# Gathering expert rows as fp16 halves, 64 at a time, and turning them with an fp16 matmul

## The chip, the cores and the metric

The kernel runs on one core of one Trainium2 chip. The metric is the device time of one execution in microseconds; several executions are taken and their median counts. The profile is of one more execution. The engines go by their names in the profile: PE (TensorE, with PEld for its weight loads), DVE (VectorE), ACT (ScalarE), POOL (GpSimd) and SP (SyncE, which issues transfers only).

## The reference

4096 tokens of 1024 numbers go through a gated cross attention and then through a mixture of experts with one shared expert:

```python
x = x + tanh(g_xattn[0]) * xattn(layernorm(x), ctx, ctx, ...)
x = x + tanh(g_ffn[0]) * ffn(layernorm(x), ...)

def ffn(x, w_gate, w_shared_up, w_shared_down, w_up, w_down):   # TOPK = 6, CAP = 512, E = 64
    su = x @ w_shared_up; y_s, g_s = split(su, 2)
    shared = silu(g_s) * y_s @ w_shared_down
    scores = sigmoid(x @ w_gate); idx = top_k(scores, TOPK)
    w = scores[idx] / scores[idx].sum()
    x_disp[e, pos] = x[token]                  # up to 512 rows for each expert, in token order
    up = x_disp[e] @ w_up[e]; g, v = split(up, 2)      # 1024 -> 2 x 128
    out[e] = silu(g) * v @ w_down[e]                   # 128 -> 1024
    return shared + (out of a token's 6 experts * w).sum()
```

All arrays are fp32. The kernel gets near fp32 precision out of fp16 matmuls by splitting each operand in a high and a low half and adding three products.

## The kernel before

The program has three stages: attention (to about 1150 us), a routing stage over 32 tiles of 128 tokens (to about 1780 us), and the expert stage over 64 experts (to the end). All engines run programs written by hand, each in its own fixed order, tied by semaphores; nothing is scheduled by a planner.

In the routing stage a tile's output projection is summed up by DVE, normalised to `yn` (L1514), split into `yw` (high half by ACT, L1464, low half by DVE, L1644), and turned by a transposing DMA to `yt`. SP's `pass_on` issues two transfers for a tile: first the fp32 rows `yn` to `rows_dram` once they are normalised (L1280), later, once the low half is there, the transposing DMA (L1288). PE's `gate` (L1757) needs the turned tile. DVE's `route` and `place` find six experts and a position for each token, and POOL's `scatter` (L1348) writes token number and weight into a table in DRAM, 6 indirect DMAs of 128 entries. The last seven tiles are held: their shared expert is put off to the handover, where it fills PE while the first expert's rows are gathered.

In the expert stage up to 512 rows of an expert are handled as four tiles of 128 (`TPE = 4`). For each expert `e`:

- POOL's `gather` makes integer indices (L1943) and issues four indirect DMAs (L1947), 128 rows of 4 KB each, into `rows[e % 2]`, two experts ahead. Rows with no token are left out by the bounds check, which is why `rows` is zeroed once by DVE (L2116).
- PE's `turn` (L2184) turns a tile by eight fp32 transposes of 128x128 into the PSUM tile `eturn_ps`; ACT writes the high half `ext_hi` from it (L2031), DVE the low half `ext_lo` (L2094). Only one such PSUM tile exists in the loop, so turn k+1 waits for `ext_lo` of turn k.
- PE's `up_half` (L2193 to L2195) multiplies with the up weights, in four groups of twelve; one turn of the next expert stands ahead of each group. `down_tile` (L2210 to L2212) multiplies with the down weights of the expert before, four tiles of six.
- ACT and DVE write the two halves of `outs` from `edown_ps` (L2071, L2164), and POOL's `add` issues four indirect DMAs that add those rows to `out` in DRAM (L1980).
- SP loads the fp32 weights two experts ahead (L1909, L1912); ACT and DVE split them (`ew_hi` L2018, `ew_lo` L2088).

In a step POOL's order is: gather for expert e+2, then weights, then add for expert e-1. DVE's order is: for each k the subtraction of turn k, with the split of the up weights behind turn 1 and the split of the down weights behind turn 2, then the hidden activations, then the four `outs`.

Of the kernel before, what the change touches and what calls it, by code (L numbers as in the profile page):

```python
# [166 lines left out]
def attention_phase(nc, ctx, persistent, gains, wq_wo, x, ctx_t, w_qkv, b_qkv, b_v, w_o, v_dram, attn_dram):  # L167
# [107 lines left out]
    probs_zeroed = sem("probs_zeroed")  # L275
# [183 lines left out]
    def gpsimd_program(pool, early):  # L459
# [70 lines left out]
        def step(b, proj, attend, more):  # L530
            if proj and attend and b.register is None and b.base == 1:

                pool.wait_ge(w_lo_made, by_dve(CHUNKS))
                pool.memset(late[:, 2:4], 0.0).then_inc(probs_zeroed, 1)
# [23 lines left out]
    def scalar_program(act, early):  # L558
# [114 lines left out]
        def step(b, proj, attend, more):  # L673
            if proj and not opening(b):
                split_ctx(b)
            for n in range(CHUNKS):
# [11 lines left out]
                if attend:  # L688
                    for i in due(n, TURNED):
                        if b.register is None and b.base == 1 and i == 0:  # L690
                            act.wait_ge(probs_zeroed, 1)
# [361 lines left out]
def routing_phase(nc, ctx, persistent, attention, wo, x, b_o, w_gate, w_shared_up, w_shared_down, attn_dram, rows_dram,  # L1053
# [94 lines left out]
    row_landed = sem("row_landed")  # L1148
    bo_made = sem("bo_made")
    empty_made = sem("empty_made")  # L1150
    table_cleared = sem("table_cleared")
# [28 lines left out]
    held_stored = sem("held_stored")  # L1180
# [40 lines left out]
    def sync_program(sp):  # L1221
# [34 lines left out]
        def early(n):  # L1256
            if n == QKC + 1:
                load(Step(0))
                sp.dma_start(bo_row[:], b_o.to_broadcast([P, D])).then_inc(row_landed, 16)
# [10 lines left out]
        def clear():  # L1270
# [3 lines left out]
                         empty[:].rearrange("p c o -> p (c o)")).then_inc(table_cleared, 16)  # L1274
# [16 lines left out]
        def store_held():  # L1291

            for n in range(NT - HELD, NT):
                sp.wait_ge(result_made, n + 1)
                sp.dma_start(out[n * P:(n + 1) * P, :], y_of(Step(n))).then_inc(held_stored, 16)
# [26 lines left out]
    def gpsimd_program(pool):  # L1322
# [68 lines left out]
        def step(t, up, down):  # L1391
# [9 lines left out]
            if down:  # L1401
                if t.base == 2:
                    pool.wait_ge(table_cleared, 16)
                if t.base >= 4:
                    advance(t.plus(-4))
                scatter(t.plus(-2))

# [5 lines left out]
    def scalar_program(act):  # L1413
# [11 lines left out]
        def early(n):  # L1425
            if n == QKC + 4:
                split_attn(Step(0))
            if n == QKC + 5:
                act.wait_ge(row_landed, 16)
# [30 lines left out]
        def split_y(t):  # L1460
            act.wait_ge(y_normed, t.times(1, 1))

# [39 lines left out]
    def vector_program(dve):  # L1502
# [5 lines left out]
        def norm(t):  # L1508
            par = t.base % 2

            dve.wait_ge(rows_stored[par], t.half().times(16))
# [288 lines left out]
    made = {"o_made": o_made, "y_made": y_made, "y_turned": y_turned, "rows_stored": rows_stored,  # L1800
# [5 lines left out]
def expert_phase(nc, ctx, persistent, routing, w_up, w_down, rows_dram, table_dram, out):  # L1806
# [19 lines left out]
    xt_lo = [at(215968, "ext_lo0", [P, KC, CAP], F16), at(107168, "ext_lo1", [P, KC, CAP], F16)]  # L1826
# [7 lines left out]
    rows = [at(199584, "rows0", [P, TPE, D], F32), at(66208, "rows1", [P, TPE, D], F32)]  # L1834
# [3 lines left out]
    index = at(226208, "index", [P, 2, TPE], I32)  # L1838
# [26 lines left out]
    w_lo_made = [sem(f"w_lo_made{part}") for part in (UP, DOWN)]  # L1865
    turned = sem("turned")
# [33 lines left out]
    def sync_program(sp):  # L1900
        store_held = programs[0](sp)

        def load_w(e):
# [5 lines left out]
            sp.dma_start(w_in[:, par, 0:WU].rearrange("p (k n) -> p k n", k=KC),  # L1909
# [412 lines left out]
```

## Time and profile before

| | us |
|---|---|
| median of 3 executions | 3045.82 |
| lowest, highest | 3044.21, 3048.99 |
| span of the profiled execution | 3044.9 |
| two expert steps in the loop | 38.17 |
| PE busy in them | 38.17 |
| DVE, ACT, POOL busy in them | 26.13, 21.44, 24.82 |

The profile's page gives busy times for the whole span, the span in 40 slices, and the chain of work that ended last. Busy shares are means over stages with different limits, so for a stage one looks at a stretch of its own. In a timeline each row has a start, a duration, the engine, the line, the operation, the tiles written and read, and in brackets the idle time of the engine ahead of it with what ended it. A matmul's duration there is its latency; consecutive matmuls overlap, so the time that one takes is the distance between the starts. For a POOL indirect DMA the duration is the making of its descriptors, not the transfer.

### The profile page before, as it was taken

To read this page: it belongs to the slowest core of one execution; us is meant where nothing else is said; L and a number is where in the kernel's file an instruction comes from. 1 tells how busy PE (TensorE), PEld (TensorE's weight loads), DVE (VectorE), ACT (ScalarE), POOL (GpSimd) and SP (SyncE) were. 2 spreads that over 40 slices of the span, in tenths; PEclk is the share of its full clock that TensorE was granted. 3 is DMA by queue.
4 is the path that set the end of the run, shared out by engine and by line. 5 is a ranking of instruction groups with operands and counts; after the bars stand their busy time and mean duration, and the time that the engine had idled before them with its cause. 6 is when DMAs were issued, how large, how long until landed. Compare 5 with 4: busy or idle time off the path is not lost.

```text
span 3044.9 us, 62706 instructions
## 1 busy us (share of the span) xinstructions
PE 2974.3 (98%) x21264; PEld 1807.1 (59%) x21264; DVE 2203.3 (72%) x3786; ACT 1359.9 (45%) x2201; POOL 1391.1 (46%) x1325
## 2 busy tenths in 40 slices
PE   8999999999999998999999899999999999999997
PEld 6777777777777764444444445555555555555553
DVE  7777777777777777777777666666666666666664
ACT  7444444444444453111111135555555555555553
POOL 4222222222222213555555736666666666666664
PEclk9999999999999999999999999999999999999998
DMA  6334333333333345444444548999999999999995
GB/s 235 101 88 110 100 88 85 88 85 88 91 90 99 91 139 158 137 138 138 138 138 137 147 154 218 235 249 254 236 245 248 243 243 255 254 262 258 256 259 116
DMA packets 428881, 509.81 MB, mean 167 GB/s; under 512 B 234447, under 2 KB 332751, under 8 KB 428705
## 3 DMA queue, kind: packets, MB, share of 16 engines
q1 hardware_dynamic: 348832, 305.97, 33.8%
q0 software_dynamic: 79872, 201.48, 28.9%
q8 instruction: 112, 1.84, 0.3%
q14 instruction: 65, 0.52, 0.1%
HBM read 340.27 MB, written 201.79 MB: 178 GB/s over the span
## 4 chain that ended last, share of the span: by engine, by line
PE 93%; DVE 2%; issue 1%; DMA 1%; POOL 1%; ACT 1%; another core or an unknown queue 0%; ACTq 0%; POOLq 0%; SPq 0%; DVEq 0%
PE eturn_ps L2184 7%; PE proj_ps L922 7%; PE proj_ps L924 7%; PE proj_ps L923 7%; PE proj_ps L968 4%; PE v_ps L2194 4%; PE v_ps L2195 4%; PE g_ps L2194 4%; PE g_ps L2195 4%; PE g_ps L2193 4%; PE v_ps L2193 4%; PE edown_ps L2212 4%; PE edown_ps L2211 4%; PE edown_ps L2210 4%; PE proj_ps L969 4%; PE proj_ps L970 4%
## 5 line engine op out<-in xcount | busy, mean ns | idle before, releaser
L1980 POOL DMA_INDIRECT out<-outs,target x256 | 402.1, 1571 | 314.5 <-ACT outs L2071 255.5
L2094 DVE TENSOR_TENSOR ext_lo<-eturn_ps,ext_hi 128x1024 f16<-128x1024 f32 x254 | 311.2, 1225 | 254.9 <-ACT ext_hi L2031 249.4
L1947 POOL DMA_INDIRECT rows<-rows_dram,index x256 | 357.0, 1395 | 118.4 <-POOL index L1943 59.6
L2031 ACT ACTIVATE ext_hi<-eturn_ps 128x1024 f16<-128x1024 f32 x254 | 260.3, 1025 | 212.5 <-PE eturn_ps L2184 153.6
L922 PE MATMUL proj_ps<-ct_hi,wk_wv_hi 128*128 128x256 f16 x1008 | 275.8, 274 | 9.1 <-DVE wk_wv_lo L763 9.1
L2071 ACT ACTIVATE outs<-edown_ps,weight 128x512 f32<-128x512 f32 x256 | 176.1, 688 | 232.0 <-PE edown_ps L2212 222.5
L922 PE MATMUL proj_ps<-xt,wq_wo_hi 128*128 128x256 f16 x1008 | 275.5, 273 | 2.2 <-issue 1.2
L924 PE MATMUL proj_ps<-ct_hi,wk_wv_lo 128*128 128x256 f16 x1008 | 275.7, 273 | 0.0
L923 PE MATMUL proj_ps<-ct_lo,wk_wv_hi 128*128 128x256 f16 x1008 | 275.7, 273 | 0.0
L923 PE MATMUL proj_ps<-xt,wq_wo_hi 128*128 128x256 f16 x1008 | 275.3, 273 | 0.0
L924 PE MATMUL proj_ps<-xt,wq_wo_lo 128*128 128x256 f16 x1008 | 275.2, 273 | 0.0
L2164 DVE TENSOR_SCALAR outs<-edown_ps,weight 128x512 f32<-128x512 f32 x256 | 192.2, 751 | 112.0 <-PE edown_ps L2212 103.7
L2184 PE MATMUL eturn_ps<-ident,rows 128*128 128x128 f32 x2032 | 265.9, 274 | 1.1 <-issue 1.1
L2184 PEld LDWEIGHTS eturn_ps<-ident,rows 128*128 128x128 f32 x2032 | 222.6, 141 | 69.6 <-DVE ext_lo L2094 48.2
L589 ACT ACTIVATE whole<-proj_ps,bias 64x128 f32<-64x128 f32 x504 | 181.2, 360 | 170.8 <-PE proj_ps L924 164.6
L1348 POOL DMA_INDIRECT table_dram<-record,entry x192 | 208.9, 1088 | 82.8 <-issue 50.4
L499 POOL TENSOR_TENSOR sc<-sc,neg_max 128x256 f32<-128x256 f32 x64 | 40.2, 629 | 442.0 <-DVE neg_max L783 442.0
L2088 DVE SCALAR_TENSOR_TENSOR ew_lo<-ew_in,ew_hi 128x2048 f16<-128x2048 f32 (+1 forms) x128 | 223.8, 1749 | 0.3 <-ACT ew_hi L2018 0.3
L737 DVE TENSOR_SCALAR whole<-proj_ps,bias 64x128 f32<-64x128 f32 x496 | 176.7, 356 | 63.3 <-PE proj_ps L924 51.3
L2210 PE MATMUL edown_ps<-ew_hi,h_hi 128*128 128x512 f16 x512 | 194.5, 380 | 3.5 <-ACT outs L2071 3.5
L1700 PE MATMUL o_ps<-wq_wo_hi,at_hi 128*128 128x512 f16 x512 | 195.7, 382 | 1.8 <-DVE y_held L1630 1.1
L1701 PE MATMUL o_ps<-wq_wo_lo,at_hi 128*128 128x512 f16 x512 | 195.8, 382 | 0.0
(253 smaller groups left out, 7350.2 us busy)
## 6 DMA issues: line engine op xcount, KB each, us to landing
ew_in<-w_up SPq DMA_DIRECT2D x64, 1024.0 KB
ew_in<-w_down SPq DMA_DIRECT2D x64, 512.0 KB
x_in<-x SPq DMA_DIRECT2D x16, 1024.0 KB, 6.0
v_dram<-vt SPq DMA_DIRECT2D x64, 256.0 KB, 2.1
late<-v_dram SPq DMA_DIRECT2D x32, 512.0 KB, 7.7
attn_dram<-attn SPq DMA_DIRECT2D x64, 256.0 KB, 2.0
a_in<-attn_dram SPq DMA_DIRECT2D x32, 512.0 KB, 4.1
rx_in<-x SPq DMA_DIRECT2D x32, 512.0 KB, 4.3
```

The source lines that it names most:

```text
L922: pe.matmul(out, wh, hi[:, k, :], start=(k == 0), stop=False)
L923: pe.matmul(out, wh, lo[:, k, :], start=False, stop=False)
L924: last = pe.matmul(out, wl, hi[:, k, :], start=False, stop=(k == KC - 1))
L1947: pool.indirect_dma_start(out=rows[par][:, k, :], out_offset=None, in_=rows_dram, in_offset=bass.IndirectOffsetOnAxis(ap=index[:, par, k:k ...
L1980: pool.indirect_dma_start(out=out, out_offset=bass.IndirectOffsetOnAxis(ap=target[:, k:k + 1], axis=0), in_=outs[:, k, :], in_offset=None, ...
L2031: act.activation(xt_hi[e.base % 2][:, :, k * P:(k + 1) * P], turned_ps(e, k), ACT.Copy).then_inc(xt_hi_made, 1)
L2094: dve.tensor_tensor(xt_lo[e.base % 2][:, :, cols], turned_ps(e, k), xt_hi[e.base % 2][:, :, cols], ALU.subtract).then_inc(xt_lo_made, 1)
L2184: last = pe.transpose(turned_ps(e, k)[:, c, :], rows[par][:, k, c * P:(c + 1) * P], ident[:])
L2193: pe.matmul(out, wh, xt_hi[par][:, c, :], start=(c == 0), stop=False)
L2194: pe.matmul(out, wh, xt_lo[par][:, c, :], start=False, stop=False)
L2195: last = pe.matmul(out, wl, xt_hi[par][:, c, :], start=False, stop=(c == KC - 1))
L2210: pe.matmul(to, hh, w_hi[:, par, cols], start=True, stop=False)
```

## The change

The rows go to DRAM as fp16: `rows_dram` has for each token the high half and the low half side by side, 2 x 1024 fp16, stored from `yw`. The store therefore comes after the low half and right before the transposing DMA in SP's `pass_on`; ACT's `split_y` takes over the wait for the store two tiles ago from DVE's `norm`.

A tile of 128 rows is gathered by two indirect DMAs of 64 rows, both into partitions 0 to 63, side by side in the free dimension: `rows[par][k]` is [128, 2, 2048] fp16. DVE's new `move` then copies the low halves of partitions 0 to 63 to the place of the high halves in partitions 64 to 127. The eight fp32 transposes become 16 fp16 matmuls: the stationary operand is a 128x128 block of `rows` (64 high halves over 64 low halves), the moving one `squares`, two 64x64 identities one over the other, so that the product is the turned sum of both. The table is loaded a second time, in halves of 64 rows, for the indices.

The up weights come from the host in the order [expert, p, chunk, column], so that a partition's 8 KB are contiguous. The zeroing of `rows` is spread: three memsets of 64x2048 go to POOL in the held tiles (`late`), five to DVE in the handover. Some semaphores are joined; the SBUF places of `rows`, `xt_lo` and `index` change.

```diff
 def pass_on(s):
-    sp.wait_ge(y_normed, s.times(1, 1))
-    sp.sem_inc(apart, 1)
-    sp.dma_start(rows_dram[bass.ds(s.times(P), P), :], yn[:, s.base % 2]
-                 ).then_inc(rows_stored[s.base % 2], 16)
     sp.wait_ge(y_lo_made, s.times(1, 1))
     sp.sem_inc(apart, 1)
+    sp.dma_start(rows_dram[bass.ds(s.times(P), P), :], yw[:, s.base % 2].rearrange("p w d -> p (w d)")
+                 ).then_inc(rows_stored[s.base % 2], 16)
     sp.wait_ge(up_made, min(s.base, NT - HELD) if is_held(s) else s.times(1))
...
 # POOL, end of a routing step
+            if is_held(t):
+                late(t.base - (NT - HELD))
...
+        def late(q):
+            if q < 3:
+                pool.memset(rows[0][q][0:P // 2].rearrange("p h d -> p (h d)").bitcast(F32), 0.0
+                            ).then_inc(routed["consts_made"], 1)
+            if q == 3:
+                pool.tensor_tensor(squares[:], ident[:, 0:P // 2], ident[:, P // 2:P], ALU.add
+                                   ).then_inc(routed["consts_made"], 1)
...
 # SP
-            sp.dma_start(w_in[:, par, 0:WU].rearrange("p (k n) -> p k n", k=KC),
-                         w_up[bass.ds(e.times(D), D), :].rearrange("(k p) n -> p k n", p=P)
-                         ).then_inc(w_landed[UP][par], 16)
+            sp.dma_start(w_in[:, par, 0:WU],
+                         w_up[bass.ds(e.times(P), P), :]).then_inc(w_landed[UP][par], 16)
...
 # POOL gather
-            pool.tensor_copy(index[:, par, :], table[:, bass.ds(e.times(TPE), TPE), 0]).then_inc(index_made, 1)
+            pool.tensor_copy(index[:, par], halves[:, :, bass.ds(e.times(TPE), TPE), 0]).then_inc(index_made, 1)
...
             for k in range(TPE):
-                pool.indirect_dma_start(
-                    out=rows[par][:, k, :], out_offset=None, in_=rows_dram,
-                    in_offset=bass.IndirectOffsetOnAxis(ap=index[:, par, k:k + 1], axis=0),
-                    bounds_check=N - 1, oob_is_err=False).then_inc(gathered[par][k], 16)
+                if e.register is None and e.base == 1:
+                    pool.wait_ge(rows_zeroed, k + 2)
+                for h in range(2):
+                    pool.indirect_dma_start(
+                        out=rows[par][k][0:P // 2, h, :], out_offset=None, in_=rows_dram,
+                        in_offset=bass.IndirectOffsetOnAxis(ap=index[:, par, h, k:k + 1], axis=0),
+                        bounds_check=N - 1, oob_is_err=False).then_inc(gathered[par][k], 16)
...
 # DVE
+        def move(e, k):
+            par = e.base % 2
+            dve.wait_ge(gathered[par][k], e.half().times(32, 32))
+            dve.tensor_copy(rows[par][k][P // 2:P, :, 0:D], rows[par][k][0:P // 2, :, D:2 * D]).then_inc(lo_moved, 1)
...
             for k in range(TPE):
                 if up and more(e, 1):
+                    if k < TPE - 1:
+                        move(e.plus(1), k + 1)
                     turn(e.plus(1), k)
...
                     if k == 0:
                         dve.wait_ge(weight_made, s.times(1, 1))
+                    if up and k == 2 and more(e, 2):
+                        move(e.plus(2), 0)
                     dve.wait_ge(rows_added[k], s.times(16))
...
 # PE turn
-            pe.wait_ge(gathered[par][k], e.half().times(16, 16))
+            pe.wait_ge(lo_moved, e.times(TPE, k + 1))
...
             for c in range(KC):
-                last = pe.transpose(turned_ps(e, k)[:, c, :], rows[par][:, k, c * P:(c + 1) * P], ident[:])
+                for h in range(2):
+                    last = pe.matmul(turned_ps(e, k)[:, c, h * P // 2:(h + 1) * P // 2],
+                                     rows[par][k][:, h, c * P:(c + 1) * P], squares[:], start=True, stop=True)
...
-        "w_up": a[f + "w_up"].reshape(E * D, 2 * HR),
+        "w_up": a[f + "w_up"].reshape(E, KC, P, 2 * HR).transpose(0, 2, 1, 3).reshape(E * P, KC * 2 * HR),
```

On POOL, at the head of an expert step in the loop, there stand before (rows named ISA and REGISTER_ALU are waits and counters):

```order
L1943 COPY index<-table 128x4
L1944 ISA
L1947 DMA rows_140<-rows_dram,index 128x1024 x4
L1955 REGISTER_ALU
L1959 ISA
L1959 COPY weight<-table 128x4
L1970 ISA
L1972 ISA
L1972 COPY target<-table 128x4
L1973 REGISTER_ALU
L1976 REGISTER_ALU
L1980 DMA out<-outs,target 4096x1024
```

and after the change, at the same place:

```order
L1956 COPY index<-halves 64x8
L1957 ISA
L1963 DMA rows_0_140<-rows_dram,index 64x2048 x2
L1963 DMA rows_1_141<-rows_dram,index 64x2048 x2
L1963 DMA rows_2_142<-rows_dram,index 64x2048 x2
L1963 DMA rows_3_143<-rows_dram,index 64x2048 x2
L1971 REGISTER_ALU
L1975 ISA
L1975 COPY weight<-table 128x4
L1987 REGISTER_ALU
L1989 ISA
L1989 COPY target<-table 128x4
```

One indirect DMA of 128 rows for each of four tiles has become two of 64 rows for each, ahead of the same copies of weight and target and the adds behind them.

On DVE, at the head of an expert step in the loop, before (`ext_lo` are the subtractions of the turns, `ew_lo` the splits of the weights):

```order
L2094 TENSOR_TENSOR ext_lo_134<-eturn_ps,ext_hi_132 128x8x128
L2092 REGISTER_ALU
L2094 TENSOR_TENSOR ext_lo_134<-eturn_ps,ext_hi_132 128x8x128
L2087 ISA
L2088 SCALAR_TENSOR_TENSOR ew_lo<-ew_in,ew_hi 128x2048
L2092 REGISTER_ALU
L2094 TENSOR_TENSOR ext_lo_134<-eturn_ps,ext_hi_132 128x8x128
L2150 REGISTER_ALU
L2152 SCALAR_TENSOR_TENSOR egated<-g_ps,egsig 128x512
L2088 SCALAR_TENSOR_TENSOR ew_lo<-ew_in,ew_hi 128x1024
L2092 REGISTER_ALU
L2094 TENSOR_TENSOR ext_lo_134<-eturn_ps,ext_hi_132 128x8x128
```

and after:

```order
L2148 COPY rows_1_145<-rows_1_145 64x2x1024
L2109 ISA
L2111 TENSOR_TENSOR ext_lo_134<-eturn_ps,ext_hi_132 128x8x128
L2148 COPY rows_2_146<-rows_2_146 64x2x1024
L2109 REGISTER_ALU
L2111 TENSOR_TENSOR ext_lo_134<-eturn_ps,ext_hi_132 128x8x128
L2104 ISA
L2105 SCALAR_TENSOR_TENSOR ew_lo<-ew_in,ew_hi 128x2048
L2148 COPY rows_3_147<-rows_3_147 64x2x1024
L2109 REGISTER_ALU
L2111 TENSOR_TENSOR ext_lo_134<-eturn_ps,ext_hi_132 128x8x128
L2193 REGISTER_ALU
```

A copy of the next tile's low halves now stands ahead of each subtraction, the last of them between the split of the up weights and the third subtraction; the fourth copy stands among the `outs` further down.

## Rows read from the trace of the kernel before

**Rows 1.** The page: span, busy time (share) and instructions, and the chain by engine.

```profile
span 3044.9 us, 62706 instructions
...
PE 2974.3 (98%) x21264; PEld 1807.1 (59%) x21264; DVE 2203.3 (72%) x3786; ACT 1359.9 (45%) x2201; POOL 1391.1 (46%) x1325
...
PE 93%; DVE 2%; issue 1%; DMA 1%; POOL 1%; ACT 1%; another core or an unknown queue 0%; ACTq 0%; POOLq 0%; SPq 0%; DVEq 0%
```

**Rows 2.** Windows: length, busy time by engine, granted clock, DMA share, GB/s; two expert steps.

```profile
2411.63:2449.80 38.17, 38.17 (x210) 20.85 (x210) 26.13 (x26) 21.44 (x25) 24.82 (x22) 1.00 0.93 242
```

**Rows 3.** Timeline of PE, one expert step: start, duration, engine, line, operation.

```profile
2408.01 1.04 PE L2184 MATMUL eturn_ps<-ident,rows 128*128 128x128 f32 x8
2408.88 0.38 PE L2193 MATMUL g_ps<-ext_hi,ew_hi 128*128 128x512 f16 x1
...
2411.50 1.09 PE L2184 MATMUL eturn_ps<-ident,rows 128*128 128x128 f32 x8
...
2418.27 0.38 PE L2195 MATMUL v_ps<-ext_hi,ew_lo 128*128 128x512 f16 x1
2418.48 1.04 PE L2184 MATMUL eturn_ps<-ident,rows 128*128 128x128 f32 x8
```

**Rows 4.** Timeline of PE: first gate matmul of a tile, and what follows its 32.

```profile
1705.74 0.20 PE L1757 MATMUL gate_pos_ps<-wg_hi,yt_held 128*128 128x64 f16 x1 [1.54 <-DMA yt_held<-yw]
...
1706.68 0.38 PE L1700 MATMUL o_ps<-wq_wo_hi,at_hi 128*128 128x512 f16 x1
```

**Rows 5.** Timeline of POOL, one expert step.

```profile
2406.09 1.62 POOL L1980 DMA_INDIRECT out<-outs,target  x1 [3.91 <-ACT outs L2071]
...
2411.76 1.54 POOL L1980 DMA_INDIRECT out<-outs,target  x1 [0.30 <-issue]
...
2414.44 1.08 POOL L1947 DMA_INDIRECT rows<-rows_dram,index  x1 [0.94 <-POOL index L1943]
2415.83 2.18 POOL L1947 DMA_INDIRECT rows<-rows_dram,index  x1 [0.31 <-issue]
2418.31 1.00 POOL L1947 DMA_INDIRECT rows<-rows_dram,index  x1 [0.30 <-issue]
2419.62 1.37 POOL L1947 DMA_INDIRECT rows<-rows_dram,index  x1 [0.30 <-issue]
...
2421.13 0.18 POOL L1972 CAST target<-table 128x4 int32 x1
2425.22 1.62 POOL L1980 DMA_INDIRECT out<-outs,target  x1 [3.91 <-ACT outs L2071]
```

**Rows 6.** Timeline of DVE in the same step.

```profile
2414.83 2.28 DVE L2088 SCALAR_TENSOR_TENSOR ew_lo<-ew_in,ew_hi 128x2048 f16<-128x2048 f32 x1
2417.15 1.23 DVE L2094 TENSOR_TENSOR ext_lo<-eturn_ps,ext_hi 128x1024 f16<-128x1024 f32 x1
...
2418.89 1.22 DVE L2088 SCALAR_TENSOR_TENSOR ew_lo<-ew_in,ew_hi 128x1024 f16<-128x1024 f32 x1
```

**Rows 7.** Timeline of POOL and groups by line of DVE: a scatter, the normalising.

```profile
1517.99 0.97 POOL L1348 DMA_INDIRECT table_dram<-record,entry  x1 [0.30 <-issue]
...
L1514 DVE TENSOR_SCALAR yn<-y,rmoments,rrstd 128x1024 f32<-128x1024 f32 x27 | 21.7, 804 | 0.2 <-POOL rrstd L1337 0.2
```

**Rows 8.** Held tiles: waits of PE (1640:1900), timeline of SP, a memset of POOL.

```profile
PE gate_pos_ps L1757 <- DMA yt_held<-yw: 8.4, 4, 4.1
...
1711.25 0.34 SPq L1280 DMA_DIRECT2D rows_dram<-yn  x1
1713.68 2.42 SPq L1288 DMA_TRANSPOSE yt_held<-yw  x1
...
L534 POOL MEMSET late<- 128x2048 f32 x1 | 1.8, 1806 | 0.0
```

**Rows 9.** Timeline of POOL in the handover: the fourth gather of expert 0.

```profile
1779.31 5.12 POOL L1947 DMA_INDIRECT rows<-rows_dram,index  x1 [0.31 <-issue]
```

**Rows 10.** DMA queues, two expert steps (2411:2449): packets, MB, share of 16 engines.

```profile
q0 software_dynamic: 2292, 6.06, 69.5%
```

More of the change, by code:

```diff
@@ L533, in step @@
                 pool.wait_ge(w_lo_made, by_dve(CHUNKS))
-                pool.memset(late[:, 2:4], 0.0).then_inc(probs_zeroed, 1)
+                pool.memset(late[:, 2:4], 0.0).then_inc(consts_made, 1)
             if proj and not opening(b):
@@ L1179, in routing_phase @@
     out_stored = [sem(f"out_stored{i}") for i in range(2)]
-    held_stored = sem("held_stored")
+    held_stored = [sem(f"held_stored{i}") for i in range(2)]
     counted = sem("counted")
@@ L1294, in store_held @@
                 sp.wait_ge(result_made, n + 1)
-                sp.dma_start(out[n * P:(n + 1) * P, :], y_of(Step(n))).then_inc(held_stored, 16)
+                sp.dma_start(out[n * P:(n + 1) * P, :], y_of(Step(n))).then_inc(held_stored[n >= NT - HELD + 4], 16)
         def step(t, up, down):
@@ L1320, in sync_program, with gpsimd_program @@
         return store_held
-    def gpsimd_program(pool):
+    def gpsimd_program(pool, late):
         def add_bias(t):
@@ L1461, in split_y @@
             act.wait_ge(y_normed, t.times(1, 1))
+            act.sem_inc(apart, 1)
+            act.wait_ge(rows_stored[t.base % 2], t.half().times(16))
+            act.sem_inc(apart, 1)
             act.wait_ge(y_turned, t.times(16, -16))
@@ L1832, in expert_phase @@
     h_lo = at(123552, "h_lo", [P, 2, CAP], F16)
-    rows = [at(199584, "rows0", [P, TPE, D], F32), at(66208, "rows1", [P, TPE, D], F32)]
+    ROWS_AT = ((199584, 207776, 215968, 154272), (74400, 133792, 141984, 191392))
+    rows = [[at(place, f"rows{i}_{k}", [P, 2, 2 * D], F16) for k, place in enumerate(ROWS_AT[i])] for i in range(2)]
+    halves = at(94880, "halves", [P // 2, 2, E * TPE, 2], F32)
     outs = at(175008, "outs", [P, TPE, D], F32)
     table = at(224160, "table", [P, E * TPE, 2], F32)
-    index = at(226208, "index", [P, 2, TPE], I32)
+    index = at(226304, "index", [P // 2, 2, 2, TPE], I32)
+    squares = at(226368, "squares", [P, P // 2], F16)
     target = at(226240, "target", [P, TPE], I32)
@@ L1931, in gpsimd_program @@
     def gpsimd_program(pool):
-        programs[1](pool)
+        def late(q):
[5 more added lines that the diff above has]
+                                   ).then_inc(routed["consts_made"], 1)
+        programs[1](pool, late)
         def gather(e):
@@ L1938, in gather @@
             for k in range(TPE):
-                pool.wait_ge(gathered[par][k], e.half().times(16))
+                pool.wait_ge(gathered[par][k], e.half().times(32))
                 pool.sem_inc(apart, 1)
@@ L1967, in add @@
                     pool.wait_ge(routed["out_stored"][par], 16 * ((NT - HELD + 1 - par) // 2))
-                pool.wait_ge(routed["held_stored"], 16 * HELD)
+                for i, stored in enumerate((4, HELD - 4)):
+                    pool.wait_ge(routed["held_stored"][i], 16 * stored)
             for k in range(TPE):
@@ L2108, in split_h, with clear_rows @@
                               ).then_inc(h_lo_made, 1)
-        def clear_rows(par):
-            if par == 1:
+        def clear_rows(par, k):
+            if (par, k) == (0, 3):
+                for r in range(2):
+                    dve.wait_ge(routed["out_stored"][r], 16 * ((NT - HELD + 1 - r) // 2))
+            if (par, k) == (1, 0):
                 dve.wait_ge(routed["y_turned"], 16 * NT)
@@ L2170, in step @@
                 split_h(e)
+                move(e.plus(2), 0)
         steps(dve, first, step)
```

49 lines of the change are left out of this document (32 added, 17 removed).

## The prediction

> **What bounds the kernel now.** I read the page's first and fourth parts, then single stretches. TensorE is busy 98% of a span of 3044.9 us and the chain that ended last is 93% PE [rows 1]. Then I asked where the change works: the 64 expert steps, from about 1800 us to the end. Two steps are one turn of the loop. That stretch is 38.17 us long, PE is busy in all of it at a granted clock of 1.00, and no PE idle stands in it, so one expert costs 19.08 us and PE alone sets that [rows 2]. VectorE has 26.13 us of work in it, 13.07 per expert; POOL 24.82 without the gaps between its instructions; the 16 DMA engines are busy 0.93 [rows 2].
>
> Inside a step each group of eight fp32 transposes holds PE for 0.87 us (2408.01 to 2408.88), and twelve up matmuls follow (2408.88 to 2411.50, 2.62); a 512-column matmul is 0.21 to 0.22 apart from the next [rows 3]. The step is 4 x 0.87 of turning and the rest up and down matmuls.
>
> The reader should then look at who has little room behind PE. POOL: from the first add of one expert (2406.09) to the first of the next (2425.22) are 19.13 us, and 3.91 of them are the only idle stretch, ended by the outs that PE's down matmuls give. So POOL occupies 15.22 us per expert: four adds, the index, four gathers, two small copies [rows 5]. VectorE has a tight spot too: the subtraction of the third turn starts at 2417.15, right when the splitting of the up weights (2414.83, 2.28 long) ends, itself ends at 2418.38, and PE starts the fourth turn at 2418.48 [rows 3, 6]. There is no slack between the two.
>
> **The change, part by part.**
>
> *The turn on PE.* Eight fp32 transposes become 16 fp16 matmuls with a 128x128 stationary and 64 moving columns. The same form stands in this trace: the 32 gate matmuls, each with its own weight load, run from 1705.74 to 1706.68 [rows 4]. That is 0.94 for 32, so 0.47 for 16. Gain 0.87 - 0.47 = 0.40 per turn, 1.60 per expert; PE alone would need 17.5 us. PE is the path now, so all of it counts until something else is late.
>
> *The copy on VectorE.* Four copies per expert of 64 x 2 x 1024 fp16 are new, each queued ahead of a subtraction in VectorE's order. No row shows a 16-bit copy. Nearest by bytes: the normalising row moves 1024 fp32, the same 4096 bytes per partition, in 0.80 [rows 7]; by elements the 2048-element split, 2.28 [rows 6]. I take 0.80, because both are one-source instructions between SBUF and SBUF, and keep 2.28 as the bad end; the good end is 0.4 (half the 0.80, since elements are half as wide). With 0.80 VectorE has 13.07 + 3.2 = 16.3 us of work, less than 17.5. But at the tight spot the copy for the fourth turn stands between the split and the third subtraction. With the shorter turns PE wants its fourth turn 3 x (0.47 + 2.62) = 9.27 us after its first. The split began 3.33 after the second turn (2411.50 to 2414.83); that is 2.93 with a turn 0.40 shorter, so it begins at 3.09 + 2.93 = 6.02, ends at 8.30, copy to 9.10, subtraction (1.23) to 10.33. PE waits about 1.1 of the 1.6 us won. This chain gives 19.08 - 1.60 + 1.06, about 18.6 us per expert; the bounds of the copy make it 18.2 to 20.0.
>
> *The gathers on POOL.* Four gathers of 128 rows become eight of 64. POOL's instructions stand 0.30 apart. An unhindered gather costs 1.00 (2418.31); the two at 2415.83 and 2419.62 took 2.18 and 1.37 [rows 5]. Those ended 0.90 and 0.88 after the two splits of VectorE ended at 2417.11 and 2420.11 [rows 6]: the gather stood while VectorE held something it needs, 1.18 + 0.37 = 1.55 us per expert. What does a gather of 64 rows cost? No row has fewer than 128. An 8-byte scatter of 128 rows takes 0.97 [rows 7], a 4 KB gather 1.00, so bytes do not matter. An accumulating add of 128 rows takes 1.54 to 1.62 [rows 5], 0.55 more for one more access per row. If the gather holds one such share, halving the rows saves 0.28 and leaves 0.72. Bounds: 0.50 (all of it per row) and 1.00 (none of it). I take 0.72.
>
> POOL per expert: 15.22 less the 6.55 of the four gathers (2414.44 to 2420.99) is 8.67. Then 8 x (0.72 + 0.30) = 8.16, the 1.55 of waits that stay, and waits for the four new copies, between 0 and 4 x 0.80; I take half, 1.6, as POOL then is nearly always about to start something. Sum 19.98. From the bounds: 8.67 + 6.40 + 1.55 = 16.6, and 8.67 + 10.40 + 1.55 + 3.2 = 23.8. At 20.0 POOL no longer hides behind PE: it becomes the bound, 0.9 us per expert above before. Who waits then: the adds come late, the outs of the next expert wait for them, and PE's down matmuls wait for the outs.
>
> A rule speaks against halving the rows: the Trainium skill, DMA: Bandwidth & Descriptors, section Anatomy of one DMA, calls descriptor generation on this path small, with many descriptors to be had before the cost grows; by it a gather of 64 rows would stay near 1.00 and POOL's sum would be 22.2. No row here has fewer than 128 rows, so nothing shows it.
>
> *Weights contiguous.* Rows of 1 KB become 8 KB. PE has no idle time in the stretch [rows 2], so no load of weights is late now, and this is nothing on the path; it lightens DMA.
>
> *Ahead of the experts.* The rows are now stored right before the transposing DMA in SP's queue; before, the store went 2.43 us earlier (1711.25, 1713.68). In the last seven tiles the gate waited for turned tiles four times, 8.4 us in all [rows 8]. I price 0.3 to 2.4 us for each of seven, 1 us taken: 7. Three memsets of 64x2048 go to POOL in these tiles; a 128x2048 one took 1.81 [rows 8]; 0 to 5.4, 3 taken. In the handover, expert 0 has twice the gathers beside five memsets and copies; one gather stood 5.12 us there [rows 9], so 0 to 5, 0 taken as the held tiles' matmuls cover it. Sum +10, bounds 2 to 27.
>
> **The sum.** The span is 3044.9 and the median 3045.82, so 1 us lies around it. 60 steps have gathers and adds together: 60 x (20.0 - 19.08) = 55, plus 10, on 3045.8: 3110 us.
>
> **The rivals.**
> - *PE keeps its gain* (faster): gathers of 64 rows cost little over 0.50, the copies do not hold POOL, and the copy takes about 0.4 or finds a gap. Then 17.5 to 17.9 us: 62 x -1.5 + 10 gives about 2963. For it: POOL's lower bound is 16.6. Against: the tight spot on VectorE. Decides at a gather below 0.5.
> - *VectorE's order sets the step* (faster, little): POOL fits, the tight spot gives 18.6: 62 x -0.5 + 10, about 3025. It needs a gather below about 0.57.
> - *The gather costs the same for 64 rows* (slower, much): 8.67 + 8 x 1.30 + 1.55 + 1.6 = 22.2 us, about 3243.
> - *The copy is slow*: at 2.28 VectorE has 13.07 + 9.1 = 22.2 us of work, about 3243.
> - *The DMA engines become the bound*: they are busy 0.93 x 19.08 = 17.7 us per expert, and the software queue has 69.5% of them, 13.3 us [rows 10]. If gathers into 64 partitions took twice their time and are a quarter of that, 17.7 + 3.3 = 21.0, about 3171. The Trainium skill, SBUF — State Buffer, section Door 1, says that partitions 0 to 63 reach only half of the ports; no row here shows it. Against: the share also passes 1.0 in some stretches, so it counts overlapping packets.
> - *No change*: POOL's and VectorE's sums meet at 18.9 to 19.0 and the 10 us ahead eat the rest.
>
> **How the numbers follow.** POOL bound near 20 (19.3 to 21.3, 3070 to 3190): 0.42. Gather price fixed 0.12, slow copy 0.05, DMA 0.08. VectorE's order 0.14, full gain 0.12, no change 0.07. A difference under 0.2% (6 us) cannot be told from none here. Faster 0.26, same 0.07, slower 0.67. The range leaves out the full gain below and most of the highest cases above: 2995 to 3240. The likeliest case's own range is 3070 to 3190.
>
> **What would show it.** Right: POOL's idle stretch before the first add is gone; gathers 0.6 to 0.8 and eight of them; PE has idle time that ends with outs or ext_lo; the turn's 16 matmuls take 0.47; the loop is about 40 us for two experts. Wrong: gathers near 0.5 or below and POOL still idle before the adds, PE without idle time and a loop near 35 to 37 us. If the copies show over 2 us each the price of the copy is wrong; if PE waits for gathered rows, DMA is.

## The result

The changed kernel takes 3225.86 us (median of 4 executions), the kernel before, on the same chip, 3045.11 (4): a ratio of 1.0593, 95% interval 1.0576 to 1.0609, 181 us slower. Slower was forecast, but by 65 us.

The page of the changed kernel first: span, busy times, the chain by engine, and the groups of POOL's two indirect DMAs and of the copy. They answer to [rows 1].

```profile
span 3227.8 us, 67784 instructions
...
PE 2949.0 (91%) x23312; PEld 1718.6 (53%) x23312; DVE 2385.6 (74%) x4045; ACT 1356.9 (42%) x2201; POOL 1664.6 (52%) x1585
...
PE 55%; DMA 14%; issue 12%; DVE 8%; POOL 8%; ACT 1%; POOLq 1%; DVEq 0%; SPq 0%; ACTq 0%
...
L1963 POOL DMA_INDIRECT rows<-rows_dram,index x512 | 568.9, 1111 | 200.8 <-issue 130.1
L1997 POOL DMA_INDIRECT out<-outs,target x256 | 432.4, 1689 | 156.0 <-issue 62.4
...
L2148 DVE COPY rows<-rows 64x2048 f16<-64x2048 f16 x256 | 178.6, 698 | 209.2 <-DMA rows<-rows_dram,index 203.9
```

PE has done less work (2949.0 against 2974.3 us, although in part at a lower clock) in a longer span: 91% busy instead of 98%. 45% of the chain is not PE any more. The 512 gathers took 1111 ns each in the mean.

Windows (columns as in [rows 2]): two expert steps, then two stretches inside the second of the timelines below, then 1000 us of the loop:

```profile
2416.21:2460.51 44.30, 37.88 (x278) 18.52 (x276) 31.54 (x34) 21.42 (x24) 33.98 (x31) 0.96 0.97 222
2508.00:2513.50 5.50, 5.43 (x28) 2.51 (x29) 4.01 (x3) 1.02 (x1) 4.26 (x4) 0.51 0.83 155
2513.70:2524.90 11.20, 11.20 (x81) 5.53 (x80) 8.40 (x11) 6.35 (x9) 9.06 (x10) 1.00 0.77 213
1900.00:2900.00 1000.00, 847.43 (x6191) 409.99 (x6190) 720.35 (x774) 485.95 (x547) 760.64 (x687) 0.95 0.95 215
```

This pair of experts takes 44.30 us instead of 38.17, and PE is idle for 6.42 of them. POOL's timeline over one expert, the answer to [rows 5]:

```profile
2416.21 1.58 POOL L1997 DMA_INDIRECT out<-outs,target  x1 [1.17 <-DVE outs L2209]
2418.10 1.90 POOL L1997 DMA_INDIRECT out<-outs,target  x1 [0.31 <-issue]
...
2423.34 0.57 POOL L1956 CAST index<-halves 64x8 int32 x1
2424.85 2.87 POOL L1963 DMA_INDIRECT rows<-rows_dram,index  x1 [0.94 <-POOL index L1956]
2428.02 0.96 POOL L1963 DMA_INDIRECT rows<-rows_dram,index  x1 [0.30 <-issue]
...
2435.50 0.94 POOL L1963 DMA_INDIRECT rows<-rows_dram,index  x1 [0.31 <-issue]
2436.45 0.58 POOL L1975 COPY weight<-table 128x4 f32 x1
2436.99 0.18 POOL L1989 CAST target<-table 128x4 int32 x1
2438.35 1.58 POOL L1997 DMA_INDIRECT out<-outs,target  x1 [1.18 <-DVE outs L2209]
```

POOL is never free. The eight gathers stand from 2424.85 to 2436.44, 0.94 each where nothing holds them, 0.30 apart. The idle stretch ahead of the first add is 1.17 us at one of the two experts shown and 1.18 at the other. I read it not as waiting for outs, as its label says, but as what lies between the cast of `target` and the DMA that reads it; the runs with early casts below test that. One expert: 22.14 us. Over the 1000 us POOL is busy 0.76, or 16.4 us of the 21.60 that one expert takes in the mean; the gaps of its order (ten of 0.30, 0.94 and 1.17) are another 5.1, so hardly anything is left.

PE, one stretch where it waits (answer to [rows 3]):

```profile
2503.74 0.38 PE L2245 MATMUL g_ps<-ext_hi,ew_lo 128*128 128x512 f16 x1
2508.07 1.01 PE L2233 MATMUL eturn_ps<-squares,rows 128*128 128x64 f16 x16 [3.95 <-DVE ext_lo L2111]
2508.89 0.61 PE L2243 MATMUL g_ps<-ext_hi,ew_hi 128*128 128x512 f16 x1
2509.30 0.63 PE L2244 MATMUL g_ps<-ext_lo,ew_hi 128*128 128x512 f16 x1
...
2513.70 0.63 PE L2233 MATMUL eturn_ps<-squares,rows 128*128 128x64 f16 x16
2514.17 0.38 PE L2243 MATMUL v_ps<-ext_hi,ew_hi 128*128 128x512 f16 x1
```

The undisturbed turn takes 0.47 (2513.70 to 2514.17), as forecast. But PE stood still for 3.95 us ahead of the second turn, and the up matmuls after it are 0.43 apart instead of 0.22: the granted clock from 2508.0 to 2513.5 was 0.51, which is the lower of the two levels, 1.2 GHz, and 1.00 again from 2513.7. The wait for `ext_lo` leads back to VectorE, whose copy waits for the gathered rows (waits of 1900:3180, us in total, times, longest). Its instance in this stretch, from VectorE's timeline, stands in the last line:

```profile
DVE rows L2148 <- DMA rows<-rows_dram,index: 197.5, 87, 8.2
PE eturn_ps L2233 <- DVE ext_lo L2111: 146.9, 95, 4.2
...
2505.98 0.69 DVE L2148 COPY rows<-rows 64x2048 f16<-64x2048 f16 x1 [3.96 <-DMA rows<-rows_dram,index]
```

### The profile page after: what moved, and what is told of

It reads as the page before. It is cut to its first block, busy times and chain, and to the rows that moved or that the text cites. A ratio compares the mean times of both kernels' runs of the same rounds, so it can differ in the third digit from the quotient of the medians.

```text
span 3227.8 us, 67784 instructions
## 1 busy us (share of the span) xinstructions
PE 2949.0 (91%) x23312; PEld 1718.6 (53%) x23312; DVE 2385.6 (74%) x4045; ACT 1356.9 (42%) x2201; POOL 1664.6 (52%) x1585
## 4 chain that ended last, share of the span: by engine, by line
PE 55%; DMA 14%; issue 12%; DVE 8%; POOL 8%; ACT 1%; POOLq 1%; DVEq 0%; SPq 0%; ACTq 0%
DMA rows<-rows_dram,index 7%; PE proj_ps L921 7%; PE proj_ps L922 7%; PE proj_ps L923 7%; DMA out<-outs,target 4%; POOL out L1997 3%; PE proj_ps L967 3%; POOL rows L1963 3%; PE proj_ps L968 3%; PE proj_ps L969 3%; PE o_ps L1700 3%; PE o_ps L1701 3%; PE o_ps L1702 3%; DMA ew_in<-w_up 3%; DVE ew_lo L2105 2%
## 5 line engine op out<-in xcount | busy, mean ns | idle before, releaser
L1963 POOL DMA_INDIRECT rows<-rows_dram,index x512 | 568.9, 1111 | 200.8 <-issue 130.1
L1997 POOL DMA_INDIRECT out<-outs,target x256 | 432.4, 1689 | 156.0 <-issue 62.4
L2233 PE MATMUL eturn_ps<-squares,rows 128*128 128x64 f16 x4064 | 167.8, 197 | 207.2 <-DVE ext_lo L2111 151.4
L2148 DVE COPY rows<-rows 64x2048 f16<-64x2048 f16 x256 | 178.6, 698 | 209.2 <-DMA rows<-rows_dram,index 203.9
L2233 PEld LDWEIGHTS eturn_ps<-squares,rows 128*128 128x128 f16 x4064 | 148.8, 100 | 306.4 <-issue 236.2
L2035 ACT ACTIVATE ew_hi<-ew_in 128x2048 f16<-128x2048 f32 (+1 forms) x128 | 189.3, 1479 | 57.3 <-DMA ew_in<-w_up 57.2
L2243 PE MATMUL g_ps<-ext_hi,ew_hi 128*128 128x512 f16 x512 | 212.1, 414 | 0.0
```

Source lines behind the costliest of these rows:

```text
L1963: pool.indirect_dma_start(out=rows[par][k][0:P // 2, h, :], out_offset=None, in_=rows_dram, in_offset=bass.IndirectOffsetOnAxis(ap=index[: ...
L1997: pool.indirect_dma_start(out=out, out_offset=bass.IndirectOffsetOnAxis(ap=target[:, k:k + 1], axis=0), in_=outs[:, k, :], in_offset=None, ...
L2035: act.activation(w_hi[w], w_in[w], ACT.Copy, scale=SCALE).then_inc(w_hi_made[part], 1)
L2233: last = pe.matmul(turned_ps(e, k)[:, c, h * P // 2:(h + 1) * P // 2], rows[par][k][:, h, c * P:(c + 1) * P], squares[:], start=True, stop ...
L2243: pe.matmul(out, wh, xt_hi[par][:, c, :], start=(c == 0), stop=False)
```

## Experiments

Four theories stand against each other. **POOL**: an indirect DMA costs POOL nearly the same for 64 rows as for 128; eight per expert make POOL the bound, and late rows, waiting copies and the lower clock follow from that. **DMA**: rows that go to 64 partitions keep the DMA engines busy for longer and land late. **Copy**: the copies in VectorE's order, with their waits, cost the step its gain. **Weights**: the new layout of the up weights hurts. Times are medians with the ratio to the kernel before on the same chip. The time per expert is worked out from the groups of the adds: from the first add's start to the last one's, less three adds of one expert (5.6 us), over 63.

| kernel | us | ratio (95%) | us per expert |
|---|---|---|---|
| before | 3045 | 1 | 18.95 |
| changed | 3226 | 1.0593 (1.0576 to 1.0609) | 21.60 |
| before, eight gathers | 3201 | 1.0522 (1.0502 to 1.0543) | 21.26 |
| changed, four gathers of 8 KB | 3158 | 1.0378 (1.0359 to 1.0397) | 20.68 |
| changed, half rows, no copies | 3233 | 1.0621 (1.0581 to 1.0662) | 21.84 |
| changed, small copies | 3208 | 1.0535 (1.0510 to 1.0560) | 21.45 |
| before, weights contiguous | 3044 | 0.9992 (0.9982 to 1.0001) | 18.95 |
| changed, weights as before | 3228 | 1.0599 (1.0581 to 1.0616) | 21.58 |
| four gathers, all partitions, no copies | 2972 | 0.9758 (0.9742 to 0.9775) | 17.72 |
| the same with the copies | 3044 | 0.9997 (0.9987 to 1.0006) | 18.74 |
| changed, early casts | 3158 | 1.0386 (1.0361 to 1.0410) | 20.45 |
| half rows, no copies, early casts | 3148 | 1.0330 (1.0313 to 1.0347) | 20.51 |
| two tiles fp16, early casts | 3016 | 0.9900 (0.9883 to 0.9916) | 18.40 |
| three tiles fp16, early casts | 3011 | 0.9882 (0.9865 to 0.9898) | 18.27 |

### The kernel before with eight gathers

```diff
+for h in range(2):
     pool.indirect_dma_start(
-        out=rows[par][:, k, :], ..., in_offset=...(ap=index[:, par, k:k + 1], axis=0), ...)
+        out=rows[par][h * P // 2:(h + 1) * P // 2, k, :], ..., in_offset=...(ap=half_index[:, par, h, k:k + 1], axis=0), ...)
```

> The kernel before with each gather of 128 fp32 rows made as two of 64 rows of 4 KB, one into partitions 0 to 63 and one into 64 to 127; nothing else is changed, there are no copies and the turn stays fp32. POOL theory (an indirect DMA costs POOL the same for 64 rows as for 128, and eight of them make POOL the bound): POOL per expert 8.67 + 8 x 1.24 + 1.55 = 20.1 us instead of PE's 19.08, so 60 x 1.1 = 63 us more, near 3110; if POOL is the whole of the loss of the changed kernel, 3190 to 3230. DMA theory (the rows land late since they go to 64 partitions) and copy theory (the copy in VectorE's order waits for the landing): both parts are absent here, so under 3070, POOL's idle stretch of 3.91 us taking nearly all of it.

Measured: 3200.77, 156 of the 181 us, with no copy and the fp32 turn. POOL's timeline over one expert:

```profile
2419.08 1.58 POOL L1985 DMA_INDIRECT out<-outs,target  x1 [1.17 <-issue]
...
2425.68 1.38 POOL L1947 CAST half_index<-halves 64x8 int32 x1
2428.00 0.99 POOL L1952 DMA_INDIRECT rows<-rows_dram,half_index  x1 [0.94 <-POOL half_index L1947]
...
2437.33 0.94 POOL L1952 DMA_INDIRECT rows<-rows_dram,half_index  x1 [0.30 <-issue]
...
2439.77 1.58 POOL L1985 DMA_INDIRECT out<-outs,target  x1 [1.17 <-issue]
```

The same picture: no free time, gathers of 0.94, the fixed 1.17, and 20.69 us for this expert. The count of the gathers makes POOL full here too. It costs more than the 3110 that I worked out, because that sum lacked the 1.17: with it the 20.1 us per expert become 21.3, and 21.26 were measured. A limit of this run: each gather here goes to 64 partitions as well, so it does not exclude the DMA theory by itself; the run with half rows below does.

### Four gathers of 8 KB, half rows without copies, small copies

```diff
 # four gathers of 8 KB
-for h in range(2): ... out=rows[par][k][0:P // 2, h, :], in_=rows_dram
+out=rows[par][k][0:P // 2].rearrange("p h d -> p (h d)"), in_=rows_dram.rearrange("(n w) d -> n (w d)", w=2)
...
 # half rows, no copies: index 2 * token for partitions 0 to 63, 2 * token + 1 for 64 to 127
-out=rows[par][k][0:P // 2, h, :], in_=rows_dram
+out=rows[par][k][:, h, 0:D], in_=rows_dram.rearrange("n (w d) -> (n w) d", w=2)
...
 # small copies
-dve.tensor_copy(rows[par][k][P // 2:P, :, 0:D], rows[par][k][0:P // 2, :, D:2 * D])
+dve.tensor_copy(rows[par][k][P // 2:P, :, 0:16], rows[par][k][0:P // 2, :, D:D + 16])
```

> The changed kernel with four gathers per expert instead of eight: each takes 64 rows of 8 KB (pairs of neighbouring tokens, so not the expert's own rows) into the same 64 partitions. Bytes, partitions, copies and fp16 turns stay; POOL issues four indirect DMAs less. POOL theory: POOL falls back to some 15 to 16 us, PE or VectorE's order sets the step at 17.5 to 18.6, so 2970 to 3050. DMA theory and copy theory: the landing and the copies are as before, so 3180 to 3240.

> The changed kernel with eight gathers per expert, each of 128 half rows of 2 KB into all 128 partitions (high halves to 0 to 63, low halves to 64 to 127), so that VectorE's copies fall away; the fp16 turn stays. POOL theory: POOL still issues eight, 20.1 us or a little more, so 3100 to 3150 at most without the copies' hold on it, and PE's idle time ends with outs or ext_lo for late adds. DMA theory (64 partitions) and copy theory: both causes are gone, so PE keeps its gain, 2960 to 3030.

> The changed kernel with VectorE's copies cut to 16 of 1024 columns of each half (most low halves are left out of the sum); every wait and the order stay. Theory that the copy's own time matters (4 x 0.69 = 2.8 us of VectorE per expert, and the hold on POOL): 62 x 1 to 2.8, so 3050 to 3165. POOL theory and DMA theory: at most the hold on POOL goes, within 40 us of the changed kernel, 3185 to 3226. If the copy hurts by its wait for the landing and not by its work: the same, 3190 to 3226.

Measured: 3157.77, 3233.42, 3208.24. The run with four gathers contradicts the plain POOL theory: 68 us less, but far above 3050. Its POOL waits again ahead of the first add:

```profile
2413.68 1.68 POOL L1997 DMA_INDIRECT out<-outs,target  x1 [3.46 <-ACT outs L2090]
```

Its DMA share is 1.01. Windows of 1900:2900 of this run and of the run with half rows, with the DMA share in the last column but one:

```profile
1900.00:2900.00 1000.00, 881.02 (x6503) 426.82 (x6502) 754.77 (x813) 508.95 (x575) 614.00 (x528) 0.97 1.01 233
```

```profile
1900.00:2900.00 1000.00, 844.58 (x6122) 405.24 (x6120) 583.78 (x585) 476.67 (x541) 766.91 (x677) 0.94 0.80 213
```

The share times the time per expert is the DMA engines' time for one expert: 1.01 x 20.68 = 20.9 us with 64 partitions; 0.80 x 21.84 = 17.5 with nearly the same bytes (4.7 MB per expert instead of 4.8) spread over 128. In the changed kernel it is 0.95 x 21.60 = 20.5. A share near 1 is no proof by itself (further down a run has 0.98 with PE 99% busy), but it points to a second bound just under POOL's, and the run with copies below tests it. The run with half rows shows the other side: the DMA engines have room, no copy is there, and it is as slow as the changed kernel. Eight gathers are enough by themselves; here the adds are slower too (1973 ns in the mean, 1689 in the changed kernel). The run lies 83 us over the span that I had given it under POOL theory (3100 to 3150), which again lacked the 1.17 and these slower adds. The copies' own work is worth 18 us at most (the run with small copies also zeroes all 128 partitions of `rows`), as POOL theory had it (the run came out inside its span, 3185 to 3226). That span nearly coincides with the one for a copy that hurts by its wait (3190 to 3226), so this run does not separate the two; the half rows, as slow without any copy, do.

### The weights' layout

```diff
-w_in[:, par, 0:WU].rearrange("p (k n) -> p k n", k=KC), w_up[bass.ds(e.times(D), D), :].rearrange("(k p) n -> p k n", p=P)
+w_in[:, par, 0:WU], w_up[bass.ds(e.times(P), P), :]
```

The kernel before with this edit alone, and the changed kernel without it.

> The kernel before with the up weights in contiguous 8 KB rows for a partition, nothing else. PE sets the step and has no idle time there, so a landing that comes earlier gives nothing: 3038 to 3052. If the long rows kept the gathers and adds waiting on the DMA engines, over 3060.

> The changed kernel with the up weights in rows of 1 KB as before, nothing else. POOL theory (POOL is busy from end to end at 22.1 us per expert): the layout stands beside POOL and changes little, 3210 to 3250. If the new wait of the weights' split for the up weights (57 us in 40 times in the changed kernel) came from the layout and held the step, 3150 to 3200. DMA theory (the DMA engines are a second bound close below): slower, over 3250.

Measured: 3044.01 (0.9992) and 3227.72 (within 2 us of the changed kernel). The layout is worth nothing in either. The wait for `w_up` that is new in the changed kernel does not come from it: with the old layout that wait is longer (from 1900 to 2900 127.2 us in 44 times, against 28.9 in 27), and the whole takes the same time.

### Four gathers into all partitions, without and with the copies

```diff
+out=rows[par][k][:, 0, :], in_=rows_dram, in_offset=...(ap=whole[:, par, k:k + 1], axis=0)   # 128 rows of 4 KB
...
 # with the copies
+dve.tensor_copy(rows[par][k][P // 2:P, 1, :], rows[par][k][0:P // 2, 0, :])
```

> The changed kernel with four gathers per expert of 128 rows of 4 KB into all 128 partitions, no copies, and the fp16 turn of 16 matmuls with 64 columns kept (it mixes the wrong rows, so the sum is not the expert's). Theory of two bounds (POOL by the count of indirect DMAs, under it the DMA engines by the 64 partitions): both are gone, POOL needs 16.4, the DMA engines some 17 (0.77 x 22 in the run with half rows), PE 17.5; 2960 to 3010. If the step is held by something else that the fp16 turn brings (VectorE's order, TensorE's clock after idle time), 3030 or more.

> The version with four gathers of 128 rows of 4 KB into all partitions and the 64-column turn (2972), with VectorE's four copies of 64 x 2048 fp16 per expert put back where the changed kernel has them, with their waits for the landing (what they copy is not used; the rows are still the wrong ones). It differs from the version with four gathers of 64 rows of 8 KB (3158) in the partitions and the row length alone. If the copies in VectorE's order are what holds that one, 3120 to 3160; if the DMA engines with 64 partitions are, the copies cost what my order for VectorE gave, 18.2 to 18.6 us per expert and so 3000 to 3030, or nothing, 2975.

Measured: 2972.05 and 3043.98. Without the copies PE keeps its gain: 17.72 us per expert, where I had worked out 17.5. The window 2000:2800, and POOL's wait ahead of an add:

```profile
2000.00:2800.00 800.00, 792.97 (x6104) 390.06 (x6101) 582.56 (x584) 476.66 (x540) 571.12 (x494) 1.00 0.98 267
```

```profile
2404.86 1.61 POOL L1999 DMA_INDIRECT out<-outs,target  x1 [2.15 <-ACT outs L2094]
```

PE is busy 99% at a granted clock of 1.00, and POOL waits 2.15 us for outs. With the copies the whole gain is gone: 18.74 us per expert. In VectorE's timeline of that run the split, a copy and the subtraction stand back to back, and PE's turn (second fence) waits for the subtraction:

```profile
2401.01 2.28 DVE L2105 SCALAR_TENSOR_TENSOR ew_lo<-ew_in,ew_hi 128x2048 f16<-128x2048 f32 x1
2403.32 0.69 DVE L2148 COPY rows<-rows 64x2048 f16<-64x2048 f16 x1
2404.04 1.22 DVE L2111 TENSOR_TENSOR ext_lo<-eturn_ps,ext_hi 128x1024 f16<-128x1024 f32 x1
```

```profile
2405.41 0.63 PE L2233 MATMUL eturn_ps<-squares,rows 128*128 128x64 f16 x16 [0.95 <-DVE ext_lo L2111]
```

This is the tight spot of the prediction, at nearly the size worked out for it (18.6 us per expert); the time is 14 us over the span that I had given the run under this theory (3000 to 3030). The tight spot is not quite alone: ACT waited there for `weight` too, which stands behind POOL's gathers (117 us in 51 times from 1900 to 2900). Against this run the one with four gathers of 8 KB has the same count of gathers and the same copies, and differs in the 64 partitions and the row length (and 2% in bytes): 3157.77 - 3043.98 = 114 us. These two runs alone do not tell the partitions from the row length. The DMA engines' time does: the changed kernel has 4 KB rows like this run, and its 20.5 us per expert lie with the 20.9 of the 8 KB rows, while this run needs 0.94 x 18.74 = 17.6, like the half rows of 2 KB (17.5). In all six runs whose gathers go to 64 partitions, the one of the kernel before with eight gathers too, it is 20.0 to 21.2; in the other eight, 17.4 to 18.2. The window of this run:

```profile
1900.00:2900.00 1000.00, 942.69 (x7204) 460.65 (x7203) 835.90 (x901) 563.72 (x636) 731.54 (x581) 1.00 0.94 252
```

The weights land later too: ACT's `ew_hi` waits for `w_up` 107.4 us in 41 times from 1900 to 2900 with the 8 KB rows, here 16.2 in 23. So the DMA theory holds for that part; what the row length adds to the 114 us stays open.

### POOL's gaps taken out, and versions that mix

The casts of `index`, `weight` and `target` are moved ahead: `target` and `weight` before the gathers, `index` one expert earlier.

```diff
-    gather(e.plus(2))      # cast index, wait, gathers
-    weights(e)
-    add(e.plus(-1))        # cast target, wait, adds
+    weights(e)
+    targets(e.plus(-1))
+    gather(e.plus(2))
+    indices(e.plus(3))
+    add(e.plus(-1))
```

> The changed kernel with POOL's casts of indices and targets moved ahead of where they are used (the index one expert earlier, the target and the weight ahead of the gathers); nothing else. This takes the gaps of 0.94 and 1.17 us out of POOL's chain, down to 0.16 and 0.30 as in the mixed version. POOL theory (POOL is the bound in the changed kernel, and the 1.17 us that I had read as idle time is part of its chain): 1.3 to 1.7 us less per expert, 60 x 1.5 = 90, near 3135, 3110 to 3160, the low end being where the DMA engines (20.4 us per expert with 64 partitions) take over. If POOL is not what sets the step: 3200 or more.

> All four tiles gathered as 2 x 128 half rows into all partitions, no copies, fp16 turns with 64 columns, and POOL's casts early: eight gathers, the best case for them. POOL theory: the mixed version's POOL chain (18.48 less the 1.07 that it waits) and two more gathers at 1.31: 20.0 per expert, still over PE's 19.08 of before, 3100 to 3130. If the landing into 64 partitions or the copies were what the early casts leave over, 2970 to 3040.

> A mixed version: two of the four tiles are gathered as 2 x 128 half rows of 2 KB into all partitions and turned by 16 matmuls with 64 columns, the other two by one gather of 128 rows of 4 KB (both halves) and 16 matmuls with 128 columns; no copies; six gathers per expert. POOL's casts of indices and targets are moved ahead of where they are used, so that the gaps of 0.94 and 1.17 us behind them go. POOL 16.4 - 0.64 - 0.87 + 2 x 1.31 = 17.5; PE 19.08 - 2 x 0.40 = 18.3 sets the step: 3045 - 62 x 0.8 + 10 = 3005, 2985 to 3030. If the gaps stay, POOL needs 19.0 and it is 3035 to 3060; if the fp16 turn with 128 columns costs more than the fp32 one (0.87), above that.

> The mixed version with three tiles by half rows and one by whole rows: seven gathers per expert. PE 18.48 - 0.4 = 18.1; POOL 17.4 + 1.31 = 18.7 becomes the bound: 3020 to 3045, slower than the version with two tiles (3016). If POOL has more room than that, 2990 to 3010.

Measured: 3158.34, 3148.21, 3015.90, 3010.69. The changed kernel gains 68 us from nothing but POOL's order, so POOL does set its step. It stops at 20.45 us per expert, near where the run with four gathers into 64 partitions stands (20.68), with a DMA share of 0.98. With half rows the early casts give 85 us, less than I expected: 3148 against 3100 to 3130. POOL's rows of that run, and then VectorE's split at that time, show one reason: VectorE holds adds as well as gathers.

```profile
2406.15 0.21 POOL L1959 CAST index<-halves 128x16 int32 x1
2406.53 1.63 POOL L2022 DMA_INDIRECT out<-outs,target  x1 [0.17 <-issue]
2408.46 1.58 POOL L2022 DMA_INDIRECT out<-outs,target  x1 [0.30 <-issue]
2410.34 2.98 POOL L2022 DMA_INDIRECT out<-outs,target  x1 [0.30 <-issue]
2413.62 2.55 POOL L2022 DMA_INDIRECT out<-outs,target  x1 [0.30 <-issue]
...
2416.65 1.08 POOL L1984 DMA_INDIRECT rows<-rows_dram,index  x1 [0.16 <-issue]
...
2436.47 1.09 POOL L1984 DMA_INDIRECT rows<-rows_dram,index  x1 [0.16 <-issue]
```

```profile
2409.61 2.28 DVE L2143 SCALAR_TENSOR_TENSOR ew_lo<-ew_in,ew_hi 128x2048 f16<-128x2048 f32 x1
```

The gap ahead of the first add is 0.17, not 1.17, so it did belong to the cast. The add at 2410.34 took 2.98 instead of 1.55; VectorE's split ran from 2409.61 to 2411.89. One expert is 19.82 us here (2416.65 to 2436.47), the mean 20.51. The means of the groups account for that: eight gathers of 1.109, four adds of 1.927, ten gaps of 0.30 and some 0.9 for the casts with the gaps behind them make 20.5. So POOL is full here too. In the mixed version with two tiles, from which I had worked out the 20.0, VectorE's splits met the gathers (1.427 for half rows) and not the adds (1.570); here they meet the adds more.

The two mixed versions gather two or three tiles as half rows (two DMAs, 64 columns) and the others as whole rows of 4 KB (one DMA, 16 matmuls with 128 columns). They need no copy. Both are faster than both kernels: by 30 and 34 us. Contrary to what I expected, the one with three tiles does not lose to the one with two; POOL and PE are level there: PE is busy 983 of the 1000 us from 1900, and POOL has no free time in this expert of 18.11 us:

```profile
2408.76 1.09 POOL L1984 DMA_INDIRECT rows<-rows_dram,index  x1 [0.16 <-issue]
...
2426.87 1.08 POOL L1984 DMA_INDIRECT rows<-rows_dram,index  x1 [0.16 <-issue]
```

## Why the prediction was right in sign and wrong in size

**PE's gain** was right: 0.47 per turn, and 17.72 us per expert where nothing else holds (17.5 worked out).

**The gather's price is the step that failed,** and the room in POOL's idle time (next paragraph) failed beside it. I took 0.72 for 64 rows, by reading the accumulating add's 0.55 as a share per row that halves. It is 0.94 (128 half rows: 1.01, in [rows 5] 1.00), so 64 rows more cost about 0.07, and the price is nearly all per instruction. 8 x 0.22 = 1.76 us per expert. This was the rival "costs the same", at 3243 close to the time; I gave it 0.12. That it came so close is in part luck: its sum lacks the next paragraph's 1.17 and has too much for holds. The Trainium skill, DMA: Bandwidth & Descriptors, section Anatomy of one DMA, has many descriptors made before the cost grows, and the trace agrees with 0.94 for 64 rows against 1.01 for 128.

**POOL's idle time was counted too large.** In [rows 5] stand 3.91 us ahead of the first add, ended by outs. I took all of it as room; 1.17 of it stand in every kernel with the cast right ahead, also where POOL is full. So POOL occupied 16.39 us before, not 15.22. This was an omission, not a bound that I had.

With both, POOL's sum is 8.67 + 1.17 + 8 x 1.24 = 19.8 without any hold, and 21.60 measured; the holds (what a POOL DMA takes longer while VectorE is at work) are then 1.8, less than the 3.15 (1.55 + 1.60) that I took. By luck that error hid 1.3 us of the other two: 19.98 + 1.76 + 1.17 - 1.31 = 21.60. The groups say the same: 8 x (1.111 - 0.94) for the gathers and 4 x (1.689 - 1.56) for the adds are 1.9. (21.60 - 18.95) x 63 = 167 us, and 14 us ahead of the first add (it starts at 1847.6, 1833.2 before) make the 181.

**Ahead of the experts** I took 10, measured 14: about 6 by the first gather (1780.9 against 1775.3), the rest in the first steps. Two more runs with the routing stage of the changed kernel (weights as before, four gathers of 8 KB) had their first gather at 1777.9 and 1775.3, so half of the 6 or more is what that point varies by, and the terms of 7 and 3 that I had summed are not shown one by one.

**Who waits** was wrong too. I had the adds come late, the outs wait for them and PE's down matmuls wait for the outs. In the changed kernel ACT's outs waited for adds only three times, 8.6 us in all. What came late was the gathered rows: VectorE's copies waited for them 197.5 us, and PE for VectorE. The forecast path shows with half rows, where ACT's outs waited for adds 162 us in 50 times from 1900 to 3100.

**The copy** takes 0.70, 0.80 taken; its order costs what I worked out, once POOL is out of the way. **The DMA rival** (21.0 us per expert) was near as a bound, 20.5 to 20.9, but lay under POOL's. The Trainium skill, SBUF — State Buffer, section Door 1, has partitions 0 to 63 reach half of the ports; 20.5 and 20.9 us of DMA time against 17.5 and 17.6 agree in direction.

**What would show it**: the turn's 0.47 and PE's idle time ended by `ext_lo` came as named; the gathers (0.94, not 0.6 to 0.8) and the pair of experts (44.30, not about 40) did not. The gone idle stretch read right only if 1.17 counts as gone. The sign that PE waiting for gathered rows would mean a wrong price of DMA was a bad one: PE waits for rows also where the DMA engines have room (half rows without copies: DMA share 0.80, and PE waits for rows 165 us in 52 times from 1900 to 3100). POOL is full there and issues them late; that this is the reason is argued, not tested. The clock's fall after a stall I had not reckoned with; it lengthens PE's steps, but cannot be priced apart here, since POOL sets the time.

So three parts of the change take the gain of 73 us and more. Put in one after another they are the copies (72), the 64 partitions (114 more, with rows of 8 KB) and the eight gathers (68 more); in another order the shares could differ. The eight gathers are enough alone: 3148 to 3233 without the other two.

## What to carry to other kernels

An indirect DMA is paid for by the instruction: count them before splitting one, and look for the form that fetches 128 rows. Before calling an engine's idle stretch room, take off what stands there even when the engine is full: the gap between a small cast and the DMA that reads it. Where a change leans on three engines at once, sum each of them; the second bound stays unseen until the first is gone.

## What the runs showed of the hardware

Where nothing holds it, an indirect gather takes POOL 0.94 us for 64 rows of 4 KB (changed kernel) and 1.01 for 128 rows of 2 KB (half rows); rows of 8 KB change nothing (0.94 in that run). A DMA that reads what a POOL cast has just written starts 0.94 to 1.18 us after it (changed kernel); with the cast done earlier, the gap is 0.16 or 0.17 (early casts). A gather that meets VectorE's split ends about 0.9 us after the split does (0.90 and 0.88 in the kernel before), and an add 1.43 after (2410.34 above). The DMA engines' time per expert was 20.0 to 21.2 us with gathers into 64 partitions (rows of 4 and 8 KB) and 17.4 to 18.2 with 128 (rows of 2 and 4 KB). After a PE stall of 3.95 us the granted clock was 0.51 for 5.5 us, the lower of the two levels.
